# Attention's k in two token parts, scores and maxima at other places, last residual sum per row block, softplus and norm operations moved

## The edit

Attention: k is loaded in two token halves of 512; the first halves of groups 0 and 1 are issued after the fourth store, the second halves where the whole was. The scores of group 0 stand six to a v product, over four products instead of five. The maxima of the next group are turned inside step 4, after the second head, instead of at its end. MLP: the last residual sum goes by row block, each released by its own down product. Scans: softplus's error, split, heads and tails go at earlier tile numbers; four norm operations of the second half go from VectorE to GpSimd, with those behind them at later tiles; weight set 2 is loaded ahead of scan load 6, set 5 ahead of load 7.

```
-    SOFT_EXP, SOFT_ONE, SOFT_LN, SOFT_GUARD, SOFT_ERROR, SOFT_INV, SOFT_SPLIT, SOFT_HEADS, SOFT_TAILS = 2, 3, 4, 5, 5, 6, 7, 14, 15
+    SOFT_EXP, SOFT_ONE, SOFT_LN, SOFT_GUARD, SOFT_ERROR, SOFT_INV, SOFT_SPLIT, SOFT_HEADS, SOFT_TAILS = 2, 3, 4, 5, 4, 6, 5, 13, 12
...
+                load_set(2)
                 load(6)
-                for n in range(2, 5):
-                    load_set(n)
+                load_set(3)
+                load_set(4)
                 store_y(5)
+                load_set(5)
                 load(7)
-                for n in range(5, HIDDEN):
+                for n in range(6, HIDDEN):
...
+                        if i == NORM_AT + 5:
+                            pool.wait_ge(normed, NORM_STEPS + 2)
+                            nc.gpsimd.tensor_scalar(var_eps[:, :], mom[:, :, 1], EPS, None, ALU.add).then_inc(normed, 1)
+                        if i == NORM_AT + 9:
+                            second_square(nc.gpsimd, pool, 1)
...
-                        if i in (NORM_AT + 6, NORM_AT + 9):
-                            root(1, (i - NORM_AT - 6) // 3)
+                        if i in (NORM_AT + 8, NORM_AT + 13):
+                            root(1, (i - NORM_AT - 8) // 5)
...
-                        if step == 7:
-                            second_square(1)
-                        if step == 10:
+                        if step == 14:
                             both_scales(1)
-                        if step == 11:
+                        if step == 15:
...
-                dve.wait_ge(down_done, SETS)
-                nc.vector.tensor_tensor(X[UP - 1][:, :, :], X[UP - 1][:, :, :], acc_ps[:, :, :], ALU.add).then_inc(x1_done, 1)
+                for s in range(NS):
+                    dve.wait_ge(down_done, SETS + s)
+                    nc.vector.tensor_tensor(X[UP - 1][:, s, :], X[UP - 1][:, s, :], acc_ps[:, s, :], ALU.add).then_inc(x1_done, 1)
...
+                        if n == SETS - 1 and s < NS - 1:
+                            last.then_inc(down_done, 1)
...
-    WITH_V = {14: 5, 15: 5, 16: 5, 17: 5, 18: 4}
+    WITH_V = {14: 6, 15: 6, 16: 6, 17: 6}
...
-                def load_k(g):
-                    stored_out(g)
-                    stored_out(4 + g)
+                def load_k(g, t):
+                    stored_out(4 * t + g)
                     src = d["k_s"].rearrange("g a (h e) t -> g a e h t", h=4)
+                    cols = slice(t * TT, (t + 1) * TT)
                     for n, a in enumerate((0, 0, 1)):
-                        sp.dma_start(k_st[g][HD * n:HD * (n + 1)].bitcast(F32), src[g, a]).then_inc(qk_loaded[g], 16)
+                        sp.dma_start(k_st[g][HD * n:HD * (n + 1), :, cols].bitcast(F32), src[g, a, :, :, cols]).then_inc(qk_loaded[g], 16)
...
+                    if n == 3:
+                        load_k(0, 0)
+                        load_k(1, 0)
                     if n == 5:
-                        load_k(0)
+                        load_k(0, 1)
                     if n == 9:
                         load_q(0)
                     if n == 10:
-                        load_k(1)
+                        load_k(1, 1)
...
+                            if k == MAXIMA_STEP and hh == 1 and it + 1 < ITS:
+                                turn_maxima(it + 1, n + NSCORE)
                         if k:
                             weigh(it, k - 1)
                         elif it:
                             weigh(it - 1, NSTEP - 1)
-                        if k == MAXIMA_STEP and it + 1 < ITS:
-                            turn_maxima(it + 1, n + NSCORE)
```

More of the change, by code:

```diff
@@ L299, in soft_error, with second_square @@
             ops.tensor_tensor(mag, inv_w, mag, ALU.subtract).then_inc(soft, 1)
+        def second_square(ops, eng, t):
+            base = NORM_STEPS * t
+            eng.wait_ge(normed, base + 5)
+            ops.tensor_tensor(ms2[:, :], rstd1[:, :], rstd1[:, :], ALU.mult).then_inc(normed, 1)
+            eng.wait_ge(normed, base + 6)
+            ops.tensor_tensor(ms2[:, :], ms2[:, :], mom[:, :, 1], ALU.mult).then_inc(normed, 1)
+            eng.wait_ge(normed, base + 7)
+            ops.tensor_scalar(ms2[:, :], ms2[:, :], EPS, None, ALU.add).then_inc(normed, 1)
         with nc.Block() as block:
@@ L795, in moments @@
                     last.then_inc(normed, 1)
[L796 to L807, removed]
+                    if t == 0:
+                        dve.wait_ge(normed, base + 2)
+                        nc.vector.tensor_scalar(var_eps[:, :], mom[:, :, 1], EPS, None, ALU.add).then_inc(normed, 1)
                 def both_scales(t):
@@ L938, in _ @@
                 moments(0)
-                second_square(0)
+                second_square(nc.vector, dve, 0)
                 both_scales(0)
@@ L1984, in _ @@
                         maxima(1)
-                    load_k(g)
+                    for t in range(UP):
+                        load_k(g, t)
                     load_q(g)
@@ L2276, in score @@
                     if s == 0:
-                        pe.wait_ge(qk_loaded[it], 96)
+                        pe.wait_ge(qk_loaded[it], 16 * 9)
                     if it == 0 and s < 2:
```

## What the kernel has to compute

```
x: (4, 1024, 512)
x = x + L0_attn(layernorm(x))        # Mamba block, then gated MLP
x = x + L0_ffn(layernorm(x))         # attention with 16 heads of 32 channels

L0_attn(h):
  h  = h + mamba(rmsnorm(h, norm1_w))
  h  = h + (silu(xn @ gate_w.T) * (xn @ up_w.T)) @ down_w.T   # xn = rmsnorm(h, norm2_w)
mamba(u):
  z, x, B, C, dt_raw = split(u @ in_proj_w.T)
  dt = softplus(dt_raw @ dt_proj_w.T + dt_proj_b)
  state_t = exp(dt_t * A) * state_(t-1) + (dt_t * x_t) * B_t  # 512 channels x 32 states
  y_t = sum over states(state_t * C_t);  y = (y + x * D) * silu(z);  return y @ out_proj_w.T
L0_ffn(u):
  q, k, v = split(u @ (Wa * scales))
  attn = softmax(causal(q @ k.T / sqrt(32)));  return (attn @ v) @ Wp
```

## Baseline

| | before |
|---|---|
| median of the runs | 882.88 us (880.62 to 889.87) |
| profiled execution: time, span | 882.1 us, 880.4 us (core 6) |
| PE, DVE, POOL, ACT busy | 90%, 80%, 67%, 51% |
| granted TensorE clock, core 6 | 0.893 |
| spans of the cores | 865.6 to 880.4 us |

### Its profile

How to read it: one execution, slowest core, us unless ns; L and a number is a source line. 1 busy time by engine, 2 the same in 40 slices (tenths; PEclk the granted TensorE clock), 3 DMA queues, 4 the chain that set the end, 5 groups by cost and what they waited for, 6 DMA issues and landing times. The chain is left out here.

```text
span 880.4 us, 10305 instructions; the slowest of 8 cores (865.6 to 880.4 us)
## 1 busy us (share of the span) xinstructions
PE 789.3 (90%) x3342; PEld 417.7 (47%) x3342; DVE 705.6 (80%) x907; ACT 449.6 (51%) x749; POOL 589.4 (67%) x474
## 2 busy tenths in 40 slices
PE   2799878989988988989899888999989898999898
PEld 2543333434433223222233224788878786655455
DVE  5689989989999898799999999866872752755674
ACT  3464566666566446656667674344353321244353
POOL 3058798998999978688889887434552660355353
PEclk9859868958975687699999999999999998999899
DMA  8230825427229471071260406525540569245001
GB/s 234 61 91 25 189 99 119 156 69 158 87 60 250 117 179 49 0 156 49 51 128 25 144 1 226 176 73 165 151 123 9 192 178 226 63 95 159 1 1 48
DMA packets 69045, 96.51 MB, mean 110 GB/s; under 512 B 7040, under 2 KB 29824, under 8 KB 68992
## 3 DMA queue, kind: packets, MB, share of 16 engines
q1 hardware_dynamic: 68992, 95.86, 40.8%
HBM read 67.20 MB, written 24.90 MB: 105 GB/s over the span
## 5 line engine op out<-in xcount | busy, mean ns | idle before, releaser
L532 POOL TENSOR_TENSOR s_hc<-s_h,s_C_in 128x512 f32<-128x512 f32 x256 | 324.9, 1292 | 73.2 <-DVE s_h L894 61.6
L732 ACT ACTIVATE s_dt_ps<-s_dt_ps,s_negA 128x512 f32<-128x512 f32 x256 | 167.3, 661 | 117.1 <-PE s_dt_ps L1069 112.7
L877 DVE TENSOR_TENSOR s_dtxB<-four_banks,s_B_in 128x512 f32<-128x512 f32 x224 | 149.7, 668 | 20.1 <-PE four_banks L1088 15.2
L894 DVE TENSOR_TENSOR_SCAN s_h<-s_dt_ps,s_carry,s_dtxB 128x512 f32<-128x512 f32 x128 | 160.9, 1270 | 5.0 <-issue 3.1
L1069 PE MATMUL s_dt_ps<-s_both_in,s_spread 64*128 64x512 f32 x252 | 142.9, 570 | 20.3 <-DVE s_h L894 20.2
L894 DVE TENSOR_TENSOR_SCAN s_h<-s_dt_ps,s_dtxB 128x512 f32<-128x512 f32 x128 | 154.9, 1210 | 2.7 <-issue 1.5
L1088 PE MATMUL four_banks<-s_both_in,s_spread 64*128 64x512 f32 x252 | 130.3, 548 | 22.2 <-DVE s_dtxB L877 21.9
L1088 PEld LDWEIGHTS four_banks<-s_both_in,s_spread 64*128 64x128 f32 x252 | 49.4, 210 | 151.6 <-issue 76.0
L1491 POOL TENSOR_TENSOR s_w_tail<-s_raw,s_w_head 128x512 fp32r<-128x512 f32 x39 | 57.2, 1495 | 64.7 <-ACT s_w_head L1378 64.7
L1096 PE MATMUL s_y_ps<-s_hc,s_gather 128*32 128x512 f32 x512 | 85.4, 745 | 1.5 <-POOL s_hc L532 1.5
L1069 PEld LDWEIGHTS s_dt_ps<-s_both_in,s_spread 64*128 64x128 f32 x252 | 52.5, 209 | 71.4 <-DVE s_h L894 64.6
(11 more groups left out here) (366 smaller groups left out, 1491.5 us busy)
## 6 DMA issues: line engine op xcount, KB each, us to landing
both_s<-s_parts SPq DMA_DIRECT2D x28, 256.0 KB, 3.2
s_both_in<-both_s SPq DMA_DIRECT2D x28, 256.0 KB, 5.8
s_C_in<-C_s SPq DMA_DIRECT2D x28, 256.0 KB, 7.6
s_k_stack<-k_s SPq DMA_DIRECT2D x12, 512.0 KB, 7.8
k_s<-s_kq_out SPq DMA_DIRECT2D x8, 512.0 KB, 3.7
s_raw<-gate_w SPq DMA_DIRECT2D x13, 256.0 KB, 3.1
s_raw<-up_w SPq DMA_DIRECT2D x13, 256.0 KB, 3.9
s_raw<-down_w SPq DMA_DIRECT2D x13, 256.0 KB, 4.5
```

The source lines that it names most:

```text
L532: nc.gpsimd.tensor_tensor(hc[:, w % 8], h[:, w % 8], C_in[:, it % 2, v % 4], ALU.mult).then_inc(multiplied, 1)
L732: nc.scalar.activation(decay(w), decay(w), ACT.Exp, scale=negA[:, i:i + 1]).then_inc(exp_done, 1)
L877: nc.vector.tensor_tensor(dtxB[:, w % BRING], dtx_ps[:, POSITION[w] % 2], B_in[:, it % 2], ALU.mult).then_inc(b_done, 1)
L894: nc.vector.tensor_tensor_scan(h[:, w % 8], decay(w), dtxB[:, w % BRING], start, ALU.mult, ALU.add).then_inc(scanned, 1)
```

## On the chip

The edit saved 2.9% of the run time.

The kernel after takes 858.3 us (857.1 to 858.6), the kernel before 883.9 us (880.6 to 889.9) beside it: ratio 0.9713, 95% interval 0.9672 to 0.9753, faster by 2.9%. 871 us had been forecast, 863 to 879.

What follows compares the result with a forecast made beforehand. VectorE was taken to set the pace in the scans and TensorE the end from 690 us. Terms of 1.5 + 1.6 + 5 + 2.5 + 1.5 = 12 us off 882.9 gave 871 us, range 863 to 879 in 8 of 10 cases.

Steps and rivals of the forecast that it cites:

- the scans: Scans: four small norm operations off VectorE and softplus's tails ending sooner, ScalarE's 14.4 us wait mostly hidden; 1.5 us won.
- the join: Join of MLP and attention: the 2.29 us VectorE sum by row block, three quarters under the products; 1.6 us won.
- the start of the attention: First scores: early k halves bring the q load forward, 5 us; six scores per product end the transposition's wait, 2.5 us.
- the turn: Attention's later groups: maxima turned mid-step lose waits of 2.8 us in all; 1.5 us won.
- GpSimd delaying VectorE in the scans: Scans: bunched softplus work and norm operations on GpSimd hold up VectorE, 10 us lost, 886 us; slower by over 1%: 0.05.

## Afterwards

### Why the prediction was too small

**The main cause of the measured gain** is TensorE kept free of waits in the attention, and of the slow clock behind them: 12.7 us of the 23.1 us by which the cores' mean fell in the profiled executions (6.0 us up to the first exponents, 6.7 us behind them). Its largest single piece is the transposition ("turn") of the next group's maxima, moved from the end of the step into its middle. With that turn alone put back to the step's end the kernel took 865.9 us instead of 858.3 us and the cores' mean rose by 8.2 us. The second cause is about as large: the scans, worth 8.0 us between the first scan and the last, and 8.1 us when their whole part was undone. The join of MLP and attention gave 1.6 us. The forecast's five terms were 1.5 us for the scans, 1.6 us for the join, 7.5 us in two terms for the start of the attention and 1.5 us for the turn; the first and the last failed.

**The turn in the later groups: the wait was seen, its cost mis-sized by 5 us.** The forecast priced it from the waits for the maxima's DMA, 2.8 us in all, and took 1.5 us. Measured: 6.7 us between the kernels and 7.9 us with the turn alone undone. Two things were left out. First, the late turn also pushes back VectorE's reciprocal of 3.33 us and with it the next group's maxima: in the third group of heads, with the turn undone, TensorE waited on one core 0.67 us for the DMA and then 1.72 us for the maxima, and 2.4 us in all on every core, against 0.56 us for the maxima alone after. Second, behind these short idle times the granted clock went from 1.00 to 0.50 (2.4 to 1.2 GHz), for 9.8 us in the mean of the cores before and 12.0 us with the turn undone, and not at all after. From the third turn to the fourth the cores took 33.1 us with the turn undone and 27.2 us after; 1.8 us of these 5.9 us are the waits, so that some 4 us, an estimate by this difference, go to the clock. The Trainium skill, "TensorE: Matmul & The Clock Gate", section "What's actually happening", says that the gate follows how busy the array has been lately. The fall behind the waits agrees with it; the clock then stayed at 0.50 for 10.2 us on a core whose stretches show TensorE busy throughout (3.00 of 3.00 us). A stretch of the trace before had shown clock 0.93 over 800 to 850 us; the forecast charged the clock for the waits at the start and not for those here.

**The scans: the term was mis-sized by 6.5 us, and read from a part of the stage.** The forecast took 1.5 us for ScalarE's hidden waits and four small operations, because VectorE was 92 to 97% busy and waited only 4.1 us for TensorE from 95 to 265 us. Measured from the first scan to the last: 8.0 us. Of it 6.9 us are idle time of VectorE (13.2 to 9.9 us in the first 128 tiles, 13.7 to 10.1 us in the rest), and 1.1 us is work. So the waits were the larger part, and many lay outside the window that was read: up to 390 us VectorE had waited 12.3 us for TensorE, and from 330 to 390 us it was 86% busy at clock 0.77; the same part of the scans has 95% at clock 0.91 after.

In the second half of the scans softplus's tile numbers alone are worth 3.8 us, all of it between the 129th and the 173rd scan. The cores differ there in steps. With softplus's old numbers, in three kernels, 8 of 24 cores took more than 91 us for these scans and had 36 to 39 us at clock 0.50 in them. With the new numbers, in four kernels, none of 32 took over 89 us or had over 28 us at 0.50. So the gain comes with TensorE's clock. Why work that ends in the first half changes the clock in the second, and how far the slow clock causes the waits or follows from them, stays open.

In the first half either move suffices: 251.8 us with both undone, 246.2 us with softplus undone, 248.6 us with the norm undone, 248.5 us with neither. A reason in part is that the small operations were not small: on 128x4 elements VectorE took 0.98 to 1.21 us each while GpSimd worked, 0.13 to 0.17 us where it rested. The Trainium skill, "SBUF — State Buffer", section "Who interferes with whom", names a port pair that VectorE and GpSimd share under an exclusive lock when VectorE reads two SBUF inputs or works in one of its two-port modes. The traces agree for the operations with two inputs, whose ends fall on GpSimd's; whether the copies and scalar operations with one input ran in such a mode no run here shows. But between the kernels this collision explains little. After the change some of four later operations of the norm, copies and shifts, meet GpSimd's softplus products and take 0.84 to 1.32 us, so all operations of this size fell only from 5.1 to 3.9 us. The larger gain there, 3.3 us, is VectorE's idle time, and which edit of the two removes it in which case is not shown. The norm's move as such is worth no more than 1.7 us. The new order of the loads was not tried alone; from the 173rd scan to the last the kernels with the new order took 144.5 us and the two with the old one 144.9 and 145.0 us, which bounds it there.

**The start of the attention: near in sum, 6.0 us against 7.5 us forecast, with parts that missed.** The forecast gave 5 us to loading the first token half of k while the DMA queue was empty, 3 us of it by a shorter wait before the first score and 2 us by the clock, and 2.5 us to putting six instead of five scores of the first group to a v product. In the mean of the cores the load of q was issued 3.4 us sooner, the wait before the first score fell by 2.0 us, from 3.46 to 1.44 us (4.06 to 2.54 us on core 6), and the score itself came 3.0 us sooner. The wait of 1.69 us at the first turn of the maxima went on all eight cores, as forecast. The slow clock behind it, the other 0.8 us of that term, was read from one core and had been there on three of eight only. What is left, 2.3 us, came with the clock, which was at 0.50 for 1.7 us instead of 7.7 us up to the first exponents. Undone alone, the early loads of k cost 4.0 to 4.6 us and the six scores 3.1 us. Both act on the same short stretch and on the clock behind it, so the two don't add up to what the stretch gained; it also varies by itself, from 66.9 us in the kernel after to 69.1 us in one that leaves it alone, so that the gain is some 4 to 6 us.

**The join: right.** The forecast was 1.6 us from a sum of 2.29 us cut to its last quarter, and the stretch from the last scan on went from 155.8 to 154.2 us; TensorE's idle time at the join fell from 2.65 to 1.05 us on one core. No kernel had the join alone undone; with the whole scan part undone, the order of the loads included, the stretch was 154.2 us too.

**The rival, GpSimd delaying VectorE in the scans, did not come about as a loss**: VectorE's idle time fell in both halves.

### What to carry to other kernels

A wait of TensorE is priced with what the granted clock does behind it: look at the clock of the stretches that follow, and at every wait that the same late instruction causes through another engine's queue, not only at the one that bears its name. Read this on all cores: a slow clock behind a wait that one core shows may be missing on most of them. A window that stands for a whole stage is checked against the rest of the stage; here most of the waits of the scans lay outside the one that was read. A VectorE operation on a few elements is priced from its duration at that place in the trace; if it ends where GpSimd's operation ends, try a place where GpSimd rests, and look at what will meet GpSimd there instead. Two changes that act on the same stretch need not add up, so undo both together before crediting either.

### What the runs showed of the hardware

Short idle times were followed by a slow clock: with the turn undone, 0.67 and 1.72 us, with products between them, were followed by clock 0.79 and then 0.50 for 9 us of shown stretches. One wait of 1.69 us left the clock at 1.00 on three of the eight cores of the kernel with five scores and on five of the eight before, and was followed by 3.4 us at 0.50 on the others. The same VectorE product of 128x4 elements took 0.13 us with GpSimd at rest and 0.98 us beside it, another 0.16 and 1.21 us, and the shortest and the longest of this size were 0.13 and 2.9 us. A product of 128x512 on SBUF operands took 1.37 us after and 3.53 us on the same core with softplus's numbers back.
